# Dense attention on one core: which operand of the weighted sum is TensorE's weights

**Trace summary.** The page is one execution under the profiler, slowest core; times in us unless marked ns, Lnnn a source line. Parts: engine busy times, 40 slices in busy tenths (PEclk is TensorE's granted clock), DMA queues, the critical chain, the costliest instruction groups (busy, mean ns, idle before and its releaser), DMA issues. The chain is left out here.

```text
span 4719.8 us, 91070 instructions
## 1 busy us (share of the span) xinstructions
PE 3468.1 (73%) x24128; PEld 3020.2 (64%) x24128; DVE 3236.7 (69%) x10293; ACT 2427.2 (51%) x8514; POOL 2503.7 (53%) x2592
## 2 busy tenths in 40 slices
PE   3767666666667776666656777777775799996789
PEld 2556555555555555555555766767675799996788
DVE  7677767677657777677764777778785433354998
ACT  0766666666275766666627666656542100000555
POOL 5777777676277777777617777777752100000000
PEclk9687888888667878888866888888875899997555
DMA  3344444444143444444414444444423200000000
GB/s 78 100 101 104 106 113 122 113 121 110 51 99 96 109 103 115 114 120 121 111 49 98 103 105 104 104 99 108 101 63 105 94 2 2 2 1 1 2 3 3
DMA packets 576845, 384.28 MB, mean 81 GB/s; under 512 B 421913, under 2 KB 498833, under 8 KB 576343
## 3 DMA queue, kind: packets, MB, share of 16 engines
q1 hardware_dynamic: 373463, 151.17, 12.5%
q0 software_dynamic: 81344, 84.68, 9.8%
q10 hardware_dynamic: 121536, 142.57, 9.8%
HBM read 312.87 MB, written 65.24 MB: 80 GB/s over the span
## 5 line engine op out<-in xcount | busy, mean ns | idle before, releaser
L617 POOL DMA_INDIRECT arena<-node_table,arena x1660 | 1601.7, 965 | 604.4 <-issue 474.0
L772 PE MATMUL ps<-arena 128*128 128x129 f32 x4980 | 943.9, 320 | 187.1 <-DVE arena L922 103.0
L681 ACT ACTIVATE arena<-arena 128x129 f32<-128x129 f32 x2490 | 742.7, 300 | 451.2 <-DVE arena L890 443.9
L772 PEld LDWEIGHTS ps<-arena 128*128 128x128 f32 x4980 | 788.0, 225 | 274.0 <-DVE arena L922 138.0
L919 DVE TENSOR_SCALAR arena<-arena 128x128 f32<-128x128 uint16 x2490 | 883.3, 361 | 88.7 <-PE ps L772 37.8
L617 POOL DMA_INDIRECT arena<-last_node_table,arena x830 | 793.2, 956 | 281.6 <-issue 235.3
L890 DVE TENSOR_TENSOR arena<-ps,arena 128x258 f32<-128x258 f32 x1245 | 524.7, 421 | 591.2 <-PE ps L761 244.8
L1208 PE MATMUL ps<-arena 128*128 128x192 bf16 x6875 | 587.0, 247 | 12.7 <-DVEq L1368 4.9
L1208 PEld LDWEIGHTS ps<-arena 128*128 128x128 bf16 x6875 | 584.7, 98 | 14.6 <-issue 7.4
L761 PE MATMUL ps<-arena 128*128 x2496 | 503.4, 335 | 106.1 <-ACT e L671 37.6
L761 PE MATMUL ps<-arena,e 128*128 x2484 | 494.6, 331 | 110.5 <-DVE arena L890 52.2
(11 more groups left out here) (338 smaller groups left out, 4625.5 us busy)
## 6 DMA issues: line engine op xcount, KB each, us to landing
arena<-in_attr SPq DMA_DIRECT2D x1245, 96.0 KB, 2.2
arena<-slot_rows ACTq DMA_DIRECT2D x249, 320.0 KB
edge_counts<-al ACTq DMA_DIRECT2D x397, 100.0 KB
arena<-node_table,arena POOLq DMA_INDIRECT x1660
edge_counts<-stage ACTq DMA_DIRECT2D x198, 100.0 KB
arena<-last_node_table,arena POOLq DMA_INDIRECT x830
arena<-edge_counts SPq DMA_DIRECT2D x24, 500.0 KB
stage<-edge_counts SPq DMA_DIRECT2D x16, 500.0 KB
```

The lines of the kernel that those rows point to most:

```text
L617: pool.indirect_dma_start(out=RING[:, t % R_SLOTS, XO:XO + XG], out_offset=None, in_=table[:, :], in_offset=bass.IndirectOffsetOnAxis(ap=I ...
L681: ins = act.activation(PR[j % 3][:, q], PR[j % 3][:, q], ACT.Copy, accum_out=AL[w % 2][:, c:c + 1])
L772: ins = pe.matmul(BPS[j % 2][:, 0:AB], WOH[j % 2][:, q], RING[:, r + q, D32:D32 + AB], start=q == 0, stop=q == BT - 1)
```

**Starting point.**

| | before |
|---|---|
| runs, us | 4718.8 (4710.01 to 4724.73) |
| time of the profiled execution (its span), us | 4719.8 |
| TensorE matmul busy | 3468.1 us, 73% |
| TensorE weight load busy | 3020.2 us, 64% |
| VectorE busy | 3236.7 us, 69% |
| ScalarE busy | 2427.2 us, 51% |
| GpSimd busy | 2503.7 us, 53% |
| matmuls of the weighted sum (L1539) | 1250 records, 289.5 us busy, 420 ns mean |

**Task.**

```python
h = _leaky_relu(feats)
z = h @ W
el = z @ attn_l
er = z @ attn_r
e = _leaky_relu(el[src] + er[dst])
emax = jax.ops.segment_max(e, dst, num_segments=n)
ex = jnp.exp(e - emax[dst])
denom = jax.ops.segment_sum(ex, dst, num_segments=n)
alpha = ex / denom[dst]
msg = alpha[:, None] * z[src]
rst = jax.ops.segment_sum(msg, dst, num_segments=n)
return rst + bias
```

**Change tried.** The two operands of the weighted sum change places. Before, each of five pieces of 128 weighted columns is loaded as weights and the 65 columns of `Z` are streamed; the sum lies with destinations on the partitions. After, the 65 columns of `Z` are the weights and the 640 weighted columns are streamed in two matmuls (512 and 128 columns); the sum lies transposed, 65 partitions by 640 columns, in one buffer in place of two. At the end of each chunk ScalarE copies it to on-chip memory (`copy_sums`) and TensorE turns it with five transposes (`turn_sums`). The first matmul of a chunk waits for the copy of the chunk before, and the division is moved from step 2 to step 4 of the next chunk.

```diff
-        EOS = [ps[:, 3072 + 512 * k:3072 + 512 * k + 5 * (D + 1)] for k in range(2)]
+        EOT = ps[0:D + 1, 3072:3072 + CW]
+        EOS = ps[:, 2688:2688 + 5 * (D + 1)]
...
+        TURNED = [x[0:D + 1, :] for x in X2]
...
+                def copy_sums(i):
+
+                    act.wait_ge(s["mm"], NB * (i + 1))
+                    act.activation(TURNED[i % 2], EOT, ACT.Copy).then_inc(s["oh"], 1)
+
                 for i in range(NCH):
                     act.wait_ge(s["xr"], i + 1)
                     for sx in range(NB):
                         t = i * NB + sx
+                        if i and sx == 2:
+                            copy_sums(i - 1)
...
+                copy_sums(NCH - 1)
...
+                def turn_sums(i):
+
+                    pe.wait_ge(s["oh"], i + 1)
+                    if i:
+                        pe.wait_ge(s["oc"], i)
+                    for c in range(5):
+                        ins = pe.transpose(EOS[:, c * (D + 1):(c + 1) * (D + 1)], TURNED[i % 2][:, c * P:(c + 1) * P],
+                                           identf[0:D + 1, 0:D + 1])
+                    ins.then_inc(s["ot"], 1)
...
-                        if sx == 0 and i >= 2:
-                            pe.wait_ge(s["oc"], i - 1)
+                        if sx == 0 and i:
+                            pe.wait_ge(s["oh"], i)
                         pe.wait_ge(s["mu"], t + 1)
-                        for c in range(5):
-                            ins = pe.matmul(EOS[i % 2][:, c * (D + 1):(c + 1) * (D + 1)], XB[t % 2][:, c * P:(c + 1) * P], Z[:, sx],
-                                            start=sx == 0 and c == 0, stop=sx == NB - 1, skip_group_check=True)
+                        for o, n in ((0, 512), (512, CW - 512)):
+                            ins = pe.matmul(EOT[:, o:o + n], Z[:, sx], XB[t % 2][:, o:o + n], start=sx == 0, stop=sx == NB - 1)
                         ins.then_inc(s["mm"], 1)
+                        if i and sx == 1:
+                            turn_sums(i - 1)
+                turn_sums(NCH - 1)
...
-                    dve.wait_ge(s["mm"], NB * (i + 1))
-                    out_v = EOS[i % 2].rearrange("p (a b) -> p a b", b=D + 1)
+                    dve.wait_ge(s["ot"], i + 1)
+                    out_v = EOS.rearrange("p (a b) -> p a b", b=D + 1)
...
-                        if i and sx == 2:
+                        if i and sx == 4:
                             divide(i - 1)
```

More of the change, by code:

```diff
@@ L1473, in build @@
         LIMS = e32[:, :, :].rearrange("p a b -> p (a b)")[0:1, 700:702]
-        with phase(nc, "lim lims limb sel mn1 st mn t1 dg t2 xr ex mx mu mm oc bl b3 wr") as (block, s):
+        with phase(nc, "lim lims limb sel mn1 st mn t1 dg t2 xr ex mx mu mm oc bl b3 wr oh ot") as (block, s):
             @block.sync
```

**Predicted.** The prediction took VectorE to set the pace in the last stage's first four chunks and TensorE in the fifth. Its terms, -7 (fifth chunk) + 2 (end) - 1 (first four) = -6 us, gave 4712 us, range 4701 to 4728.

**Effect.** The edit hardly moved the run time (-0.41%).

The changed kernel takes 4699.65 us, the median of 16 runs (4684.91 to 4708.33); 16 runs of the kernel before, made beside them, have a median of 4717.6 us. The medians differ by 18 us; the ratio is 0.9959, with a 95% interval of 0.9950 to 0.9969, so it is 0.4% faster. The prediction said 4712 us, range 4701 to 4728.

What follows compares the result with a forecast made beforehand.

Steps and rivals of the forecast that it cites:

- the size given to the clock's rise: Fifth chunk: clock up half the time, saving about 7 us; 13 us at most with the high clock.
- the fifth chunk is where TensorE sets the pace: Last stage: only the fifth chunk is bound by TensorE; a product waits 0.57 us in a step of 2.14 us.
- I expect the wide stream to raise it, for part of the time: Last stage: the 512-column stream lifts TensorE's clock from 0.50 part of the time; about 7 us saved in the fifth chunk.
- the full 13 us: Fifth chunk: most that the high clock could save, 25 x 0.5 us, leaving VectorE's two operations, about 1.6 us a step.
- the new form would be slower than the old at the low clock: Weighted sum, low clock: a step gets slightly longer, 0.2 us more in the fifth chunk, 5 us in all.
- Add roughly 2 us at the end: End of the kernel: the copy of the sums, 0.8 us, and five transposes, about 1 us, add roughly 2 us.
- Say 1 us saved: First four chunks: copy and transposes fit beside VectorE; faster spreads and short stalls nearly cancel, 1 us saved.
- The strongest way to the other side: Last stage: clock stays low, fifth chunk 5 us, stalls 7 us, end 2 us more, giving 4733 us; slower had chance 0.10.

**Why the prediction was wrong, though the clock rose as it expected.**

The change made the kernel 0.4% faster (ratio 0.9959, interval 0.9950 to 0.9969; 4699.65 us against 4717.6 us). The main cause is TensorE's granted clock in the last stage: 0.50 to 0.51 before, 0.85 in the first four chunks and 0.93 in the fifth after. It came up because the matmuls of the weighted sum now stream more columns for each weight load. With the old loads put back (ten a step, 128 columns each) and only the stream kept at 128 columns a load in place of 65, the clock was 0.84 and 0.91 and the stage 15.2 us shorter than before, against 15.5 us with the whole change. In that run the exchange of the operands, the sums' place and the added copy and turn were as in the change, so the width of the stream is shown apart from the loads, but not apart from these. The 512-column stream, from which the prediction took its hope of a high clock, is not needed: with five streams of 128 columns a step the clock was 0.84 and 0.93.

The step that failed is the size given to the clock's rise. The prediction had the clock up for half of the fifth chunk (7 us; measured 10.2 us), and in the first four chunks it had the faster spreads nearly cancelled by stalls (1 us; measured 4.6 us). Beside it the term for the end had the wrong sign (+2 us; measured -0.7 us). The steps one by one:

**That the fifth chunk is where TensorE sets the pace** was right. Before, VectorE's product waited 0.57 us in a step of 2.14 us; now a step takes 1.59 us without a wait. From the first weighted matmul of the chunk to the end of VectorE's last product it was 54.5 us before (4657.16 to 4711.69) and is 44.3 us now (4640.05 to 4684.34): 10.2 us. With the fifth chunk alone summed in the old way the stage lost 10.7 of its 15.5 us.

**"I expect the wide stream to raise it, for part of the time"** was right in direction, and its size failed. The prediction took the clock to be up half the time in the fifth chunk and counted 7 us. It was up for nearly all of it: 0.93 with the ends, 1.00 over the 24 us in the middle, so that the term measured 10.2 us. It is not the full 13 us because the chunk's first two steps still ran at the low clock (3.99 us for two), which also held back the copy of the sums. That copy stands ahead of the exponentials on ScalarE, and it made VectorE wait 1.27 us once:

```profile
4646.24 0.82 DVE L1624 TENSOR_TENSOR e<-ps,e 128x640 f32<-128x640 f32 x1 [1.27 <-ACT e L1512]
```

**That the new form would be slower than the old at the low clock** was right: 2.40 us a step against 2.13. (The prediction's own rows, 2.44 against 2.14, give 0.30 us a step and 7.5 us for the chunk, where it wrote 0.2 and 5.) It mattered little, as the low clock does not last. The other way round, the old form is as quick as the new one when the clock is high: with the fifth chunk summed in the old way after four chunks in the new form, its first two steps took 2.44 us together, at a clock of 1.00, and the next two, at the fallen clock, 4.38 us. The form of the matmul hardly counts by itself; it counts through the clock.

**"Add roughly 2 us at the end"** had the wrong sign. The copy takes 0.70 us and the turn 0.53 us, but before the change TensorE lagged behind with the last steps at the low clock. Here is the end of the kernel after (timeline), and below it VectorE's last wait before:

```profile
4684.40 1.29 PE L1560 MATMUL ps<-arena 128*65 128x512 f32 x4 [0.30 <-DVE arena L1632]
4686.48 0.53 PE L1543 MATMUL ps<-identf,arena 65*128 65x65 f32 x5 [0.79 <-ACT arena L1499]
...
4685.73 0.70 ACT L1499 ACTIVATE arena<-ps 65x640 f32<-65x640 f32 x1 [3.71 <-PE ps L1560]
...
4687.05 0.17 DVE L1639 TENSOR_SCALAR al<-ps 128x5 f32<-128x5 f32 x1 [2.71 <-PE ps L1543]
```

```profile
4715.06 0.17 DVE L1616 TENSOR_SCALAR al<-ps 128x5 f32<-128x5 f32 x1 [3.37 <-PE ps L1539]
```

VectorE's last wait is 2.71 us, and it was 3.37 us before, when only matmuls lay in it. The term is -0.7 us, not +2. The prediction added the new work to the end without asking what of the old work still stood there.

**"Say 1 us saved" in the first four chunks** was 4.6 us, the term that missed by most. VectorE's waits there, before and after:

```profile
DVE al L1592 <- PE ps L1524: 4.0, 4, 1.0
DVE al L1580 <- PE ps L1517: 0.7, 4, 0.2
```

```profile
DVE al L1615 <- PE ps L1535: 0.7, 1, 0.7
```

The columns are the total in us, how often, and the longest. Before, VectorE waited 1.0 us for the spread and 0.2 us for the turn of the maxima in each of four chunks; now it waits once, for a spread that happened to fall at the low clock. That is 4.0 of the 4.6 us; for the other 0.6 us the traces show no cause. Stalls did not eat this up. TensorE waited 0.8 us for the copy of the sums at each of the four chunk borders, 3.2 us in all, but within the first four chunks VectorE never waited for it: at the high clock the new form's 1.29 us leave TensorE 1.10 us idle in a step of 2.39 us, in which the copy and the turn of the sums find room.

So the sum that was given as -7 + 2 - 1 = -6 us measured -10.2 - 0.7 - 4.6 = -15.5 us in the trace, and all three terms missed to the same side. That the measured time lies below the range is in part chance: 15.5 us off the 4718.8 us that the prediction started from is 4703.3 us, just above the range's lower end of 4701. The median lies 1.35 us below that end because the kernel before now has a median 1.2 us lower, and the medians differ by 18.0 us and not 15.5; nothing in the traces accounts for these 2.5 us, but the interval of the ratio (14.6 to 23.6 us) holds 15.5 us too. The range itself was narrow on this side, and its lower end is 0.38% below the time before, not within the 0.3% that the prediction gave. The strongest way to the other side, a clock that stays low, did not occur in any run that had the wider stream.

The Trainium skill, "TensorE: Matmul & The Clock Gate", Part 1, lists two states of the gate, half and full clock; the trace agrees, as short windows of the stage read 0.50 and 1.00, and 0.85 is a mean of both. The same section says that the gate goes by how busy TensorE has been recently. Read as the busy share that the profile prints, this case differs, and the measurement decides: the old form showed 45.00 us busy of 45.00 at a clock of 0.50, and the new one 19.46 of 24.00 at 1.00.

**What to carry to other kernels.**

Where TensorE is busy without a gap and its granted clock is still 0.50, look at how many columns are streamed for each weight load. Here, exchanging the operands so that the wide one is streamed brought the high clock (0.50 to 0.93 in the fifth chunk), and that was worth more than all the work that it added. Adding other matmuls in between did not bring it. Price a change of TensorE's work at both clocks, and ask for each stage which of them its pattern was seen to hold. At the end of a kernel, take the backlog that goes away out of the sum before the new work is added.

**What the runs showed of the hardware.**

- A stage can hold TensorE at the low clock though it never idles: 45 us of f32 matmuls with 128 weight columns and 65 streamed ran at 0.50. Where wide streams had raised the clock just before, it was 1.00 for the first two steps of this form and 0.50 a few steps later. Ten loads of the same width with 128 streamed columns held 1.00 over 21.55 us of the fifth chunk, with 0.21 us idle in each 1.59 us, and 0.91 over the whole of it.
- More streaming between such matmuls did not help at the amounts tried: four bf16 matmuls of 184 columns a step (edge counts, nearly all zeros, against an identity) left the clock at 0.50 in the fifth chunk and cost 0.57 us a step.
- At the high clock the load of 128 weight columns in place of 65 costs little beside a stream of 128: a step of five f32 matmuls took 1.38 us against 1.31 us.
